# Leaving out the unread bf16 products in the entry of the third stage

## The chip, the core and the metric

One core of a Trainium2 chip runs the whole program. The metric is the device time of one execution in microseconds (us). Five engines work side by side and wait for each other through semaphores: PE (TensorE, matrix products; its weight loads are listed apart as PEld), DVE (VectorE), ACT (ScalarE), POOL (GpSimd) and SP (SyncE, which issues the transfers here). The profile also lists the clock that TensorE was granted: 1.00 is 2.4 GHz, 0.50 is 1.2 GHz.

## What is computed

Sixteen sequences of 256 tokens with 128 features pass through six residual blocks:

```python
x = x + 0.5 * _L0_ffn_ref(_layernorm(x), ...)   # local attention and gated FFN, depth 2
x = x + _L0_attn_ref(_layernorm(x), ...)        # relative-position attention, 8 heads
x = x + 0.5 * _L0_ffn_ref(_layernorm(x), ...)   # the local block again, same weights
x = x + 0.5 * _L1_ffn_ref(_layernorm(x), ...)   # 64 experts, the best 8 of each token
x = x + _L1_attn_ref(_layernorm(x), ...)        # state space layer
x = x + 0.5 * _L1_ffn_ref(_layernorm(x), ...)   # the experts again
```

The change lies in the third of them. One pass of its local attention begins so:

```python
h = shift_token(x)
qkv = h @ wqkv
q, k, v = jnp.split(qkv, 3, axis=-1)
q = l2norm(q) * qs
k = l2norm(k) * ksc
q, k = rotary_xpos(q, k)
o = local_attention(q, k, v)
```

## The kernel before

The tokens go in eight groups of two sequences (512 tokens). Each group passes three stages: the first holds the first local block, the second the attention with relative positions, the third the second local block. The later half of the network runs beside them for the group before, as a guest (`Beside`): the experts beside the first and the third stage, the state space layer beside the second. Groups 1 to 6 are a hardware loop, groups 0 and 7 are written out ahead of it and behind it. The order on each engine is the order in which the program issues its instructions; nothing reorders it, and an engine that waits holds up all that is queued behind it.

`LocalFfn.run` issues a local block. It makes four passes (two layers times two sequences). The first sequence's projection, pass 0, has nothing to run beside it, and is called the entry here. On PE it has five steps k (`project_tensor`). Steps 0 to 2 make two products each with `wqkv` (L1473): queries, keys and values of two tiles of 128 tokens. ACT copies them out (L1494, L1499) and squares them (L1502). DVE sums the squares (L1526), multiplies by the rotary tables (L1512 to L1514), adds the keys (L1534) and scales them (L1538). POOL makes the inverse norms with `pow` (L1545), adds the queries (L1547) and scales them (L1551). Steps 3 and 4 each transpose one tile's keys and queries back (L1480), four products for each; the keys' wait for L1538, the queries' for L1551. ACT copies the transposed tiles (L1505). Then the attention begins: scores of the first two groups of heads (L1569 puts in the mask, L1573 multiplies), DVE's maxima (L1670), ACT's exponentials (L1648), and the projection of the second sequence between them (L1473 again).

A third stage's entry (`entered`) has more in it. The state space layer's last product (L740) runs after step 1, and after step 2 the experts' norm: the product with `centre_w` (L364), ACT's square (L380), and the product with `mean_w` (L367). Group 0's third stage has no state space layer or experts beside it yet, so these are missing there.

`keep_busy` (L143) issues products of a bf16 identity with the bf16 mask, 128 by 512, into bank 3. Nobody reads them before the bank is written again, and no semaphore is raised. In an entry 8 of them follow step 2 (in a third stage: after L367), 14 follow step 3, none step 4:

```python
if self.entered and k in self.Q0_AT:
    beside.tensor(pe, upto=self.Q0_AT[k])
if k >= 2:
    keep_busy(self.nc, self.b, 3, (8, 14, 0)[k - 2])
```

Another 12 stand in `norm_block` (L1285), ahead of the first group's first entry. First stages of later groups have no entry of their own (`carry`): their pass 0 is projected within the third stage before (`ahead`).

Of the kernel before, what the change touches and what calls it, by code (L numbers as in the profile page):

```python
# [142 lines left out]
def keep_busy(nc, b, spare, n):  # L143

    for _ in range(n):
        nc.tensor.matmul(bank(b, spare), b.ident_bf[:], b.mask_bf[:, 0:128].unsqueeze(1).broadcast_to([128, 4, 128]), start=True, stop=True)
# [1257 lines left out]
class LocalFfn:  # L1404
# [419 lines left out]
    def due(self, slot, r):  # L1824
        shares = self.CARRIED if self.carry else self.AHEAD if self.entered else self.FIRST
        n = shares[slot]
        if slot == 0:
            return n.get(r, 0)
        return (r + 1) * n // self.ROUNDS - r * n // self.ROUNDS

    def run(self, beside, transfers):
        due, R, carry, ahead = self.due, range(self.ROUNDS), self.carry, self.ahead

        def project(queue, step, i, r, at):
            if r in at:
                step(queue, i, at[r])

        with self.nc.Block() as block:
            @block.tensor
            def _(pe):  # L1840
                if carry:
                    carry.tensor(pe)
                else:
                    for k in range(5):
                        self.project_tensor(pe, 0, k)
                        if k == 1 and self.tail:
                            self.tail.tensor(pe)
                        if k == 2 and self.tail:
                            self.tail.tensor_done(pe)
                        if self.entered and k in self.Q0_AT:  # L1850
                            beside.tensor(pe, upto=self.Q0_AT[k])
                        if k >= 2:
                            keep_busy(self.nc, self.b, 3, (8, 14, 0)[k - 2])
                for r in R:
                    self.attend_tensor(pe, 0, r)
                    if carry and r == 0:
                        carry.tensor_done(pe)
                    project(pe, self.project_tensor, 1, r, self.PROJECT_AT)
                    beside.tensor(pe, due(0, r))
                for r in R:  # L1860
                    self.attend_tensor(pe, 1, r)
                    project(pe, self.mix_tensor, 0, r, self.MIX_AT)
                    beside.tensor(pe, due(1, r))
                for r in R:
                    project(pe, self.project_tensor, 2, r, self.PROJECT_AT)
                    project(pe, self.mix_tensor, 1, r, self.MIX_AT)
                    if ahead:
                        ahead.entry_tensor(pe, self, r)
                    beside.tensor(pe, due(2, r))
                for r in R:  # L1870
                    self.attend_tensor(pe, 2, r)
                    project(pe, self.project_tensor, 3, r, self.PROJECT_AT)
                    beside.tensor(pe, due(3, r))
                for r in R:
                    self.attend_tensor(pe, 3, r)
                    project(pe, self.mix_tensor, 2, r, self.MIX_AT)
                    beside.tensor(pe, due(4, r))
                for r in R:
                    if ahead:
                        project(pe, ahead.ffn.project_tensor, 0, r, self.PROJECT_AT)  # L1880
                    project(pe, self.mix_tensor, 3, r, self.MIX_AT)
                    beside.tensor(pe, due(5, r))
# [230 lines left out]
```

## Time and profile before

| what | value |
|---|---|
| median of three runs | 4749.59 us (4748.66 to 4750.04) |
| the profiled execution | 4749.3 us |
| its span, first to last instruction | 4747.2 us |
| PE busy | 3981.9 us (84%) |
| DVE / ACT / POOL busy | 2996.4 / 2767.4 / 2068.3 us (63 / 58 / 44%) |
| mean granted TensorE clock | 0.943 |

All times in rows are microseconds from the span's start. A row of the timeline merges like instructions that follow one another: its start, how long the row lasted, engine, line, operation, tiles, shape and count; in brackets how long the engine was idle before it, and what ended the wait. A PE row's length holds the run-out of its last product, so the next row on PE can begin before it has ended. An fp32 product stands as two records, a few records are missing. Busy shares are means over stages with different limits, so a step is read from its own stretch.

### The profile page before, as it was taken

The page shows a single profiled execution, that of the slowest core. Times are in us where ns is not written, and L with a number is a line of the kernel's source. Part 1 is how long each engine was busy: PE and PEld are TensorE (multiplying, and loading weights), DVE is VectorE, ACT ScalarE, POOL GpSimd, SP SyncE. Part 2 cuts the span into 40 slices and gives each one's busy share as a digit, 9 for nine tenths or more (in the row PEclk, how much of TensorE's full clock was granted, in tenths as well). Part 3 has the DMA queues.
Part 4 walks back from the last instruction along what each step waited for, and adds up shares of the span by engine and source line. Part 5 has one row for each costly group of instructions (what it writes and reads, how often), then busy time and mean ns, then how long its engine had stood idle before and what let it go on. Part 6 is the DMA issues. An engine that isn't in the chain of part 4 may idle for free. (4 is left out here: it accounts for less than half of the span.)

```text
span 4747.2 us, 54512 instructions
## 1 busy us (share of the span) xinstructions
PE 3981.9 (84%) x17140; PEld 2417.0 (51%) x17140; DVE 2996.4 (63%) x5727; ACT 2767.4 (58%) x6174; POOL 2068.3 (44%) x1349
## 2 busy tenths in 40 slices
PE   6888898888888888888987989878888888888877
PEld 4446554555445554455544555445554555545423
DVE  4436657666576674766657666666757666576564
ACT  3566557555576555665665655756557555575432
POOL 2213345444264441753436435454435444265344
PEclk9998999999999999999999999999999999999889
DMA  3020013111131111210121101311113111131122
GB/s 105 5 87 1 26 47 125 35 40 44 39 120 40 36 50 63 87 53 26 59 90 59 53 30 56 110 39 52 33 43 125 35 40 44 39 118 48 49 80 81
DMA packets 188825, 274.03 MB, mean 58 GB/s; under 512 B 23448, under 2 KB 102900, under 8 KB 188532
## 3 DMA queue, kind: packets, MB, share of 16 engines
q1 hardware_dynamic: 186340, 268.72, 17.6%
q8 instruction: 148, 2.42, 0.2%
q10 hardware_dynamic: 2192, 1.70, 0.1%
q14 instruction: 145, 1.19, 0.1%
HBM read 215.54 MB, written 54.79 MB: 57 GB/s over the span
## 5 line engine op out<-in xcount | busy, mean ns | idle before, releaser
L621 POOL TENSOR_TENSOR work<-work 128x512 f32<-128x512 f32 x512 | 666.9, 1303 | 1216.5 <-DVE work L681 1129.0
L1545 POOL TENSOR_TENSOR work<-work,minus_half 128x8 f32<-128x8 f32 x256 | 473.7, 1864 | 542.5 <-DVE work L1528 539.4
L681 DVE SCALAR_TENSOR_TENSOR work<-work,psum 128x512 f32<-128x512 f32 x528 | 362.0, 686 | 420.3 <-ACT work L613 419.5
L1648 ACT ACTIVATE work<-psum,work 128x128 f32<-128x128 f32 (+1 forms) x1024 | 391.5, 396 | 385.6 <-DVE work L1670 385.2
L589 PE MATMUL psum<-work,w_up 128*128 128x512 f32 x1024 | 546.0, 616 | 64.3 <-DVE work L681 60.4
L613 ACT ACTIVATE work<-psum 128x512 f32<-128x512 f32 x528 | 315.4, 598 | 434.1 <-PE psum L589 427.1
L595 PE MATMUL psum<-work,w_down 128*128 128x512 f32 x1024 | 541.7, 612 | 3.3 <-POOL work L621 3.3
L1473 PE MATMUL psum<-wqkv,xn 128*128 128x512 f32 x768 | 389.4, 634 | 56.1 <-PEq L404 39.4
L1613 PEld LDWEIGHTS psum<-work 128*128 128x128 f32 x3072 | 392.4, 199 | 61.6 <-issue 48.4
L1613 PE MATMUL psum<-work 128*128 128x64 f32 x3072 | 415.5, 280 | 9.2 <-ACT work L1635 8.6
L1602 PE MATMUL psum<-ident,work 128*128 128x128 f32 x1536 | 250.4, 288 | 147.0 <-ACT work L1648 112.5
L984 DVE TENSOR_TENSOR_SCAN work<-work,psum 128x256 f32<-128x256 f32 x512 | 323.2, 673 | 64.5 <-issue 36.7
L1602 PEld LDWEIGHTS psum<-ident,work 128*128 128x128 f32 x1536 | 188.1, 147 | 338.3 <-ACT work L1648 231.5
L595 PEld LDWEIGHTS psum<-work,w_down 128*128 128x128 f32 x1024 | 196.8, 194 | 255.0 <-issue 212.2
L1670 DVE TENSOR_REDUCE work<-psum 128x2 f32<-128x384 f32 (+1 forms) x384 | 212.3, 594 | 130.1 <-PE psum L1573 130.1
L1734 PE MATMUL psum<-sq,w 128*128 128x256 f32 (+1 forms) x768 | 214.8, 421 | 75.9 <-DVE sq L1795 55.9
L922 POOL TENSOR_TENSOR pair<-pair,work 128x1024 f32<-128x1024 f32 x112 | 263.7, 2354 | 8.8
L906 POOL TENSOR_TENSOR work<-work,rows 128x1024 f32<-128x1024 f32 x32 | 75.5, 2360 | 432.0 <-DVE work L984 431.9
L589 PEld LDWEIGHTS psum<-work,w_up 128*128 128x128 f32 x1024 | 182.7, 194 | 152.9 <-DVE work L681 86.8
L1505 ACT COPY work<-psum 128x512 f32<-128x512 f32 x256 | 139.6, 588 | 192.3 <-PE psum L1480 192.3
L1473 PEld LDWEIGHTS psum<-wqkv,xn 128*128 128x128 f32 x768 | 142.4, 200 | 209.9 <-issue 160.6
L1499 ACT COPY work<-psum 128x512 f32<-128x512 f32 x256 | 148.5, 596 | 167.3 <-PE psum L1473 166.8
(237 smaller groups left out, 8501.8 us busy)
## 6 DMA issues: line engine op xcount, KB each, us to landing
work<-expert_weight_rows SPq DMA_DIRECT2D x1024, 128.0 KB, 2.9
position_scores<-work SPq DMA_DIRECT2D x64, 768.0 KB, 3.5
work<-position_scores SPq DMA_DIRECT2D x64, 512.0 KB, 3.8
work<-state_readout_rows SPq DMA_DIRECT2D x72, 256.0 KB, 4.3
rows<-state_readout_rows SPq DMA_DIRECT2D x32, 256.0 KB, 3.9
sq<-state_readout_rows SPq DMA_DIRECT2D x24, 256.0 KB, 4.2
rows<-in_L_attn_q SPq DMA_DIRECT2D x8, 256.0 KB, 3.6
expert_weight_rows<-work SPq DMA_DIRECT2D x16, 128.0 KB, 2.3
```

The costliest lines, as they stand in the source:

```text
L589: nc.tensor.matmul(UP, b.w_up[:, p * 128:(p + 1) * 128], self.xn, start=True, stop=True).then_inc(self.up, 1)
L595: nc.tensor.matmul(SUM, b.w_down[:, q], self.gate_h[q % 3], start=q == 0, stop=False).then_inc(self.down, 1)
L613: nc.scalar.activation(self.tanh_h[p % self.turns][0:rows], bank(b, self.ups[p % self.turns])[0:rows], ACT.Tanh, scale=0.5).then_inc(self. ...
L621: pool.tensor_tensor(h, h, self.weights[p % self.SLOTS], ALU.mult).then_inc(self.gated, 1)
L681: v.scalar_tensor_tensor(out=self.gate_h[p % 3][0:rows], in0=self.tanh_h[p % self.turns][0:rows], scalar=1.0, in1=bank(b, self.ups[p % sel ...
L922: pool.tensor_tensor(self.sums, self.sums, self.state_pairs[n % self.turns], ALU.add).then_inc(self.added, 1)
L984: ins = v.tensor_tensor_scan(self.state_pairs[i // 2 % self.turns][:, i % 2, at], self.decays[i % 2][:, at], drive[:, at], 0.0, ALU.mult, ...
L1473: nc.tensor.matmul(out, b.xn[:, at:at + 128], b.wqkv[:, l, part * INNER:(part + 1) * INNER], start=True, stop=True).then_inc(self.projecte ...
L1545: pool.tensor_tensor(half, half, b.minus_half[:].broadcast_to([128, LH]), ALU.pow).then_inc(self.inv_norm, 1)
L1602: ins = nc.tensor.transpose(bank(b, 2)[:, n * 128:(n + 1) * 128], flat[:, n * 128:(n + 1) * 128], b.ident[:])
L1613: ins = nc.tensor.matmul(bank(b, 3)[:, head * LD:(head + 1) * LD], self.probs_t[m % 2][:, n * 128:(n + 1) * 128], self.v_sb[i % 2][:, c, h ...
L1648: ins = self.nc.scalar.activation(out[:, x, -n:] if t else out[:, x], self.scores(m)[:, x], ACT.Exp, bias=self.neg_max[i % 2][:, slot:slot ...
```

## The change

In entries of third stages `keep_busy` is no longer called. The first group's entry in its first stage, which is not `entered`, keeps both sets.

```diff
                         if self.entered and k in self.Q0_AT:
                             beside.tensor(pe, upto=self.Q0_AT[k])
-                        if k >= 2:
+                        if k >= 2 and not self.entered:
                             keep_busy(self.nc, self.b, 3, (8, 14, 0)[k - 2])
```

Nothing else is issued otherwise: DVE, ACT, POOL and SP have the same instructions in the same order. On PE three places change, in the third stage of group 0, of the loop's body and of group 7, the same way in each. In the loop's body PE issues before, from the first projections of the entry to the first scores (`ident_bf` and `mask_bf` are the unread products, `ident` the transposes):

```order
L1473 MATMUL psum<-wqkv,xn 128x512 x4
L740 MATMUL psum<-work,ssm_out_w 128x512 x2
L1473 MATMUL psum<-wqkv,xn 128x512 x2
L364 MATMUL psum<-x_late,centre_w 128x512
L367 MATMUL psum<-work,mean_w 128x512
L146 MATMUL psum<-mask_bf,ident_bf 128x512 x8
L1480 MATMUL psum<-ident,work 128x128 x8
L146 MATMUL psum<-mask_bf,ident_bf 128x512 x14
L1480 MATMUL psum<-ident,work 128x128 x8
L1569 MATMUL psum<-mask_bf,ident_bf 128x512 x2
L1573 MATMUL psum<-work 128x128 x8
```

and now, at the same place:

```order
L1473 MATMUL psum<-wqkv,xn 128x512 x4
L740 MATMUL psum<-work,ssm_out_w 128x512 x2
L1473 MATMUL psum<-wqkv,xn 128x512 x2
L364 MATMUL psum<-x_late,centre_w 128x512
L367 MATMUL psum<-work,mean_w 128x512
L1480 MATMUL psum<-ident,work 128x128 x16
L1569 MATMUL psum<-mask_bf,ident_bf 128x512 x2
L1573 MATMUL psum<-work 128x128 x8
```

The 22 unread products are gone, and the two tiles' transposes follow L367 directly; each half of them still waits for its own semaphore.

## Rows read from the trace of the kernel before

**Rows 1.** The page's head: the span.

```profile
span 4747.2 us, 54512 instructions
```

**Rows 2.** PE timeline, a third-stage entry in the loop, up to the next projection.

```profile
1432.70 3.19 PE L146 MATMUL psum<-mask_bf,ident_bf 128*128 128x512 bf16 x14
1436.18 0.63 PE L1480 MATMUL psum<-ident,work 128*128 128x128 f32 x4 [0.30 <-DVE work L1538]
1437.08 0.63 PE L1480 MATMUL psum<-ident,work 128*128 128x128 f32 x4 [0.27 <-POOL work L1551]
1438.39 0.61 PE L1569 MATMUL psum<-mask_bf,ident_bf 128*128 128x512 bf16 x2 [0.68 <-ACT work L1505]
1438.92 1.16 PE L1573 MATMUL psum<-work 64*128 64x128 f32 x16
1440.02 1.98 PE L1473 MATMUL psum<-wqkv,xn 128*128 128x512 f32 x4
```

**Rows 3.** Timeline of POOL and ACT in the same entry.

```profile
1435.57 1.37 POOL L1551 TENSOR_TENSOR work<-work 128x512 f32<-128x512 f32 x1
...
1440.91 0.37 ACT L1648 ACTIVATE work<-psum,work 128x128 f32<-128x128 f32 x1 [2.58 <-DVE work L1670]
...
1442.29 1.08 ACT L1499 COPY work<-psum 128x512 f32<-128x512 f32 x2
```

**Rows 4.** The instructions of line 146: duration ns min/median/max, first and last start.

```profile
L146 PE MATMUL psum<-mask_bf,ident_bf x210: 379/379/634, 31.9 to 4282.6; 128*128 128x512 bf16 x105
```

**Rows 5.** Timeline of another loop entry, POOL's last step and the first scores.

```profile
2573.90 1.04 POOL L1551 TENSOR_TENSOR work<-work 128x512 f32<-128x512 f32 x1
...
2576.62 0.60 PE L1569 MATMUL psum<-mask_bf,ident_bf 128*128 128x512 bf16 x2 [0.73 <-ACT work L1505]
```

**Rows 6.** First group's entry, PE by stretches: length, busy (records), granted clock, DMA.

```profile
45.60:48.98 3.38, 0.63 (x4) 1.00 1.03 241
48.98:52.40 3.42, 3.41 (x10) 0.50 1.11 218
```

**Rows 7.** PE timeline of the same entry, the first tile's query transposes.

```profile
48.99 1.09 PE L1480 MATMUL psum<-ident,work 128*128 128x128 f32 x4 [1.62 <-POOL work L1551]
```

**Rows 8.** PE timeline, one shape of score product, twice in one stage.

```profile
1447.63 0.92 PE L1573 MATMUL psum<-work 64*128 64x192 f32 x8
...
1459.64 1.65 PE L1573 MATMUL psum<-work 64*128 64x192 f32 x8
```

**Rows 9.** First projections of two third-stage entries, PE by stretches as in rows 6.

```profile
847.90:851.10 3.20, 3.20 (x4) 0.50 0.31 84
851.20:856.50 5.30, 5.30 (x13) 1.00 0.00 0
...
327.40:332.20 4.80, 4.80 (x6) 0.50 0.19 55
```

**Rows 10.** A stretch that is mostly transposes: PE by stretches, and its timeline.

```profile
369.85:373.20 3.35, 3.35 (x19) 0.50 0.01 2
373.30:376.00 2.70, 2.40 (x22) 1.00 0.00 0
```

**Rows 11.** PE timeline of that stretch, the longest row.

```profile
370.05 1.92 PE L1480 MATMUL psum<-ident,work 128*128 128x128 f32 x8
```

**Rows 12.** Some 15 us behind the scores of two entries, PE by stretches.

```profile
1455.30:1468.90 13.60, 13.13 (x56) 0.50 0.21 68
2591.95:2598.70 6.75, 5.90 (x28) 0.50 0.00 0
```

**Rows 13.** PE timeline, the same later scores in those two stages.

```profile
1492.83 0.49 PE L1569 MATMUL psum<-mask_bf,ident_bf 128*128 128x384 bf16 x2
...
2626.53 0.49 PE L1569 MATMUL psum<-mask_bf,ident_bf 128*128 128x384 bf16 x2
```

**Rows 14.** All engines over whole groups of the loop, first scores to first scores.

```profile
3719.80:4285.85 566.05, 485.56 (x2126) 298.00 (x2126) 375.27 (x712) 345.96 (x772) 263.72 (x170) 0.95 0.18 57
sum 3415.85, PE 2916.58 PEld 1787.59 DVE 2252.00 ACT 2075.79 POOL 1581.93; mean PE 486.10 PEld 297.93 DVE 375.33 ACT 345.96 POOL 263.66
```

## The prediction

> **What bounds the kernel now.** Whole-kernel shares say little about an edit that touches 20 us of each group, so I read three views of the entry: PE's timeline, those of POOL and ACT beside it, then the granted clock by stretches. All sums are made against the profiled execution, 4749.3 us: its span of 4747.2 us [rows 1] and 2.1 us around it. The median of the runs, 4749.59 us, lies 0.3 us higher, and the forecast is put on that.
>
> PE's timeline of a loop entry [rows 2] shows 14 unread products from 1432.70 on, lasting 3.19 us, then two sets of four transposes. Both waited: 0.30 us for DVE's keys, 0.27 us for POOL's queries. POOL's last step ends at 1435.57 + 1.37 = 1436.94 [rows 3], and the query transposes begin at 1437.08. So here POOL sets the time, and the unread products only fill PE's wait. Behind the transposes a single chain follows: ACT's copy, the scores at 1438.39 (PE waited 0.68 us for that copy), DVE's maxima, ACT's exponentials at 1440.91, before which ACT was idle for 2.58 us [rows 2, 3]. Nothing else was ready for ACT, so a late score makes everything after it late.
>
> **What the change removes.** Line 146 has 210 records [rows 4]. Twelve stand in the norm and 22 in the first group's entry; the other 176 are eight third stages times 22, and these go. Nothing is added and no wait is new. DVE, ACT, POOL and SP keep their order, so no transfer moves.
>
> **Part 1, PE time given back.** The first tile's transposes can come some 1.7 us earlier, but the attention needs the second tile's too, which wait for POOL as before: worth nothing, as long as POOL's chain covers it. The 14 products behind them were in the way in only two of the eight entries, where the clock was low under the first set. In one, POOL ends at 2573.90 + 1.04 = 2574.94 and the scores start at 2576.62, 1.68 us later [rows 5]; in the entry of rows 2 and 3 that distance is 1438.39 - 1436.94 = 1.45 us. The gain is 0.23 us in each of the two, about -0.5 us in all. Without the unread products the clock under the first set no longer matters.
>
> **Part 2, the clock.** Those products were also the only thing that kept PE working through these waits. Take them out of rows 2 and PE has, from the first tile's transposes (some 1430.2 to 1431.1) to the scores at 1438.39, only eight records of transposes: 7.3 us with about 1 us of work. What PE's clock does after such a stretch stands in the first group's entry: in 3.38 us PE was busy for 0.63 us, with four transposes between two waits, and the stretch after it ran at 0.50, that is 1.2 GHz [rows 6]. That happened although the first set of unread products had run just before. The second set then filled the rest of that low stretch, which lasted 3.42 us. I expect the clock to fall in all eight entries, before the second tile's transposes or during them.
>
> What it costs per entry, chain link by chain link:
> - The query transposes take 1.09 us at 1.2 GHz [rows 7], 0.63 us at 2.4 [rows 2]: +0.46 us. The key transposes have 0.9 us of room before the queries are ready: nothing.
> - The scores. One shape of the product, 64 by 192, x8, takes 0.92 us at full clock and 1.65 at half, a factor of 1.79 [rows 8]. The first scores take from 1438.39 to 1438.92 + 1.16 = 1440.08, 1.69 us [rows 2]; by that factor 3.03 us: +1.34 us.
> - The next projection. At the start of the eight entries PE worked at half clock for 3.2 us (the first row, full clock behind it) to 5.0 us (the last, from 327.3 to 332.3) before the clock came back [rows 9]. Counted from the scores' start, that leaves 0.2 to 2.0 us of the projection at half clock, a loss of 0.1 to 0.9 us. The second of its outputs is done at 1442.00 [rows 2], and ACT copies it in the second half of 1442.29 + 1.08, so from 1442.83 [rows 3]: 0.83 us of room. I take nothing.
>
> So a score chain comes 1.8 us late. Eight of them make 14.4 us, less 0.5 us: **+13.9 us**, 4749.59 + 13.9 = **4763.5 us** (+0.29%).
>
> The bounds. If the clock returns as soon as 3.2 us after the query transposes have begun, only about 1.4 us of the scores is slow, which loses 1.4 x 0.79 / 1.79 = 0.62 us: 1.08 us per entry, 8.2 us in all, 4757.8. If it stays low through the whole projection, 1.98 us grow by 1.79 to 3.54, 1.56 us more, of which 0.83 is hidden: 2.53 us per entry, 19.8 in all, 4769.4. I stay between them, nearest to the entries' own rows.
>
> **A rule against the trace.** In a stretch that started at 1.2 GHz, PE did 19 records in 3.35 us without a gap; one row of eight transposes alone takes 1.92 us of it [rows 10, 11]. Right after it the clock was 2.4 GHz. So here transposes help to bring the clock back, and the lower bound is a real case. The Trainium skill, "TensorE: Matmul & The Clock Gate" (Part 4, PE-mode transpose), says the opposite: transposes do not count as work for the clock gate in the same way as other products. By that rule the transposes ahead of the scores would do nothing for the clock, and the sum would be the upper bound, 4769.4, against my 4763.5. The trace disagrees in rows 10 and 11, though these are fp32 and the page measured bf16, so the rule keeps a small chance.
>
> **The rivals.**
> - *The low clock moves on* (4777). Some 15 us behind the scores, where PE waits again, the clock falls in every entry. In one of the six loop entries that stretch lasted 13.60 us, in another 6.75 us [rows 12]. The same later scores then begin 1492.83 - 1438.39 = 54.44 us after the first, against 2626.53 - 2576.62 = 49.91 [rows 2, 5, 13]: 4.5 us lost, and still lost 25 us after the clock was back. (This also speaks for lateness being kept.) If the shift by 1.8 us lets this happen in three more entries, it costs 13.6 us more: 4777.1. It decides by where the wait falls against the moment at which the clock is set.
> - *The clock holds* (4749, no change). If it stays up through the gap, or is back before the query transposes start, only part 1 is left: 4749.59 - 0.5 = 4749.1. For it: in rows 2 no dip shows in spite of earlier waits. Against it: rows 6. It decides in the 7.3 us before the scores.
> - *The later dips shrink* (4744, not slower). A group takes 3415.85 / 6 = 569.31 us on average, the fastest 566.05 [rows 14], with the same work. If the shift gave the six loop groups the fastest one's pattern of low clock, that would return 6 x 3.26 = 19.6 us, and 4763.5 - 19.6 = 4743.9. It decides at the dip of rows 12 and the ones behind it. That all six move the same good way is not likely.
> - *The page's rule holds* (4769.4): transposes count for nothing.
>
> That the products stay in after all can't be: the order of PE's instructions shows them gone.
>
> **How the numbers follow.** The forecast's case, 4757.8 to 4769.4, gets 0.58; the low clock moving on 0.14; the clock holding 0.12; shrinking dips 0.11; the page's rule 0.05. Slower by over 0.2% means over 4759.1, about what a measurement of this kernel can tell from no change (9.5 us). The forecast's case lies above that except for its lowest part: 0.53, and with 0.14 and 0.05 that is 0.72. Faster by over 0.2%, under 4740.1, is only the far end of shrinking dips without the score's full lateness: 0.03. The rest, 0.25, is no change. The range of 8 in 10 takes in the clock that holds at its lower end and the low clock moving on at its upper: 4748 to 4780.
>
> **What would show it.** In the changed profile, right or wrong: line 146 has 34 records left; in the eight entries the granted clock is 0.50 over the query transposes (1.09 us instead of 0.63) and the first scores (about 3.0 us instead of 1.69); POOL's last step to the exponentials, 1440.91 - 1436.94 = 3.97 us now, grows to about 5.8; loop groups last some 571 us. The forecast is wrong if that distance stays near 4.0 us, if it grows but the next stage starts no later, or if the groups differ mostly far behind the entry.

## The result and the profile after

The changed kernel takes 4768.15 us (median of six runs, 4761.88 to 4775.17), the kernel before, run beside it, 4747.74 us (4742.48 to 4750.04). The ratio is 1.0039, with a 95% interval of 1.0023 to 1.0056: slower by 0.39%, some 20 us (10.9 to 26.6), against the 13.9 us forecast. The profiled execution took 4770.17 us, 20.9 us more than the one of before (4749.3 us), and so did its span:

```profile
span 4768.1 us, 54160 instructions
```

Line 146 has lost its 176 records; the 34 that are left stand in the first group's norm and entry (compare [rows 4]):

```profile
L146 PE MATMUL psum<-mask_bf,ident_bf x34: 379/380/634, 34.2 to 56.4; 128*128 128x512 bf16 x34
```

PE's timeline in the entry that answers to [rows 2], one loop pass as there, from the first tile's transposes on:

```profile
1434.43 1.36 PE L1480 MATMUL psum<-ident,work 128*128 128x128 f32 x8
...
1439.71 1.09 PE L1480 MATMUL psum<-ident,work 128*128 128x128 f32 x4 [3.92 <-DVE work L1538]
...
1441.95 1.09 PE L1480 MATMUL psum<-ident,work 128*128 128x128 f32 x4 [1.15 <-POOL work L1551]
...
1443.72 1.03 PE L1569 MATMUL psum<-mask_bf,ident_bf 128*128 128x512 bf16 x2 [0.68 <-ACT work L1505]
1444.68 2.08 PE L1573 MATMUL psum<-work 64*128 64x128 f32 x16
1446.69 2.99 PE L1473 MATMUL psum<-wqkv,xn 128*128 128x512 f32 x4
...
1449.52 1.00 PE L575 MATMUL psum<-centroids_t,work 128*128 128x64 f32 x8
```

The same stretch with the granted clock (columns as in [rows 6]):

```profile
1431.00:1438.50 7.50, 2.41 (x11) 1.00 0.00 0
1438.60:1444.70 6.10, 3.15 (x12) 0.50 0.00 0
1444.80:1448.70 3.90, 3.90 (x19) 0.50 0.00 0
1448.80:1462.00 13.20, 8.50 (x44) 1.00 0.01 1
```

PE works for 1.36 us on the first tile, then waits 3.92 us for DVE where 14 unread products used to run. The clock is at 1.2 GHz when the second tile's transposes come (1.09 us each instead of 0.63), and stays there through both score rows: from 1443.72 to 1444.68 + 2.08 = 1446.76 is 3.04 us, where before it was 1.69 us. It is back only 5 us after the scores have begun, so most of the next projection runs slowly too, 2.99 us instead of 1.98.

The other engines in that entry, which answer to [rows 3]:

```profile
1440.77 1.04 POOL L1551 TENSOR_TENSOR work<-work 128x512 f32<-128x512 f32 x1
...
1447.59 0.37 ACT L1648 ACTIVATE work<-psum,work 128x128 f32<-128x128 f32 x1 [3.92 <-DVE work L1670]
...
1449.72 0.59 ACT L1499 COPY work<-psum 128x512 f32<-128x512 f32 x1 [0.16 <-PE psum L1473]
...
1450.56 0.42 DVE L652 TENSOR_TENSOR work<-psum,expert_bias 128x256 f32<-128x256 f32 x1 [2.48 <-PE psum L575]
...
1460.70 1.01 DVE L1670 TENSOR_REDUCE work<-psum 128x2 f32<-128x384 f32 x2
```

and DVE's two rows of the entry before:

```profile
1442.88 0.42 DVE L652 TENSOR_TENSOR work<-psum,expert_bias 128x256 f32<-128x256 f32 x1 [1.47 <-PE psum L575]
...
1453.02 1.01 DVE L1670 TENSOR_REDUCE work<-psum 128x2 f32<-128x384 f32 x2
```

All distances below are measured from the end of POOL's last step (here 1440.77 + 1.04 = 1441.81; before, 1436.94). The change leaves that step where it was: it ends 20.4 to 20.7 us behind the start of the entry's first projection before, 20.4 to 20.9 after (19.4 in group 0 in both). To ACT's first exponential: 5.78 us, before 3.97; all eight entries read 5.77 or 5.78. To DVE's routing (L652, which takes each token's best experts from the affinities that PE makes in L575): 8.75, before 5.94. To the maxima of the next, wide scores (L1670): 18.89, before 16.08. So 1.81 us are lost to the exponentials, and one more microsecond between them and the routing; from L652 to the wide maxima nothing more is lost, 10.14 us in both, because DVE works there without a gap. Over the seven entries with experts the distance to the wide maxima goes from 16.15 to 19.00 us on average, in group 0's from 11.37 to 13.19: 7 x 2.85 + 1.82 = 21.8 us, beside the 20.9 us between the spans. So close an agreement is partly luck: the same sum makes 14.1 us for the kernel without the first set below, and its profiled span is only 3.2 us longer than that of before. Single executions of the kernel before lie up to 21.5 us apart (4738.36 to 4759.91 us).

The waits say the same in sums. Those behind L1573, before and after:

```profile
  DVE work L1670: 130.1, 98
```

```profile
  DVE work L1670: 149.8, 101
```

and behind L575, before and after:

```profile
  DVE work L652: 22.7, 16
```

```profile
  DVE work L652: 31.6, 16
```

DVE waits 19.7 us longer for scores, and 8.9 us longer for the affinities.

### The profile page after: what moved, and what is told of

It reads as the page before. It is cut to its first block and busy times, and to the rows that moved or that the text cites. A ratio compares the mean times of both kernels' runs of the same rounds, so it can differ in the third digit from the quotient of the medians.

```text
span 4768.1 us, 54160 instructions
## 1 busy us (share of the span) xinstructions
PE 3968.0 (83%) x16964; PEld 2411.8 (51%) x16964; DVE 2998.3 (63%) x5727; ACT 2770.1 (58%) x6174; POOL 2066.3 (43%) x1349
## 5 line engine op out<-in xcount | busy, mean ns | idle before, releaser
L1670 DVE TENSOR_REDUCE work<-psum 128x2 f32<-128x384 f32 (+1 forms) x384 | 212.5, 595 | 149.8 <-PE psum L1573 149.8
```

## The experiments

Each time below is compared with that of the kernel before on the same chip. The entries are those of one profiled execution of each kernel.

**Each set alone.**

```diff
# e1_second_set
-keep_busy(self.nc, self.b, 3, (8, 14, 0)[k - 2])
+keep_busy(self.nc, self.b, 3, ((0, 14, 0) if self.entered else (8, 14, 0))[k - 2])
# e2_first_set
-keep_busy(self.nc, self.b, 3, (8, 14, 0)[k - 2])
+keep_busy(self.nc, self.b, 3, ((8, 0, 0) if self.entered else (8, 14, 0))[k - 2])
```

> Third-stage entries keep the 14 unread products after step 3 and lose only the 8 after step 2. Clock theory: the long empty stretch lies between the first tile's transposes and the scores, the 14 fill 3.0 of its 7.3 us, so the clock stays at 2.4 GHz in at least five of the eight entries; there the distance from POOL's last step to the exponentials is 3.97 us as before. Time within 8 us of before (4740 to 4756). Rival, each set is worth its share of the products: the distance lies between 3.97 and 5.78 everywhere, some 8 to 13 us over before.

Measured: 4764.3 us, ratio 1.0037 (1.0022 to 1.0052). The clock was up over the scores in two entries only, and even there it had been low just before. The distance to the exponentials is 3.97 and 4.36 us there, 5.32 to 5.35 in four entries, 5.78 in two. My expectation missed: the second set does not hold the clock by itself. (The profiled execution was the fastest of the six, 4752.49 us, so others may have kept the clock in fewer entries.) Three entries by stretches, from POOL's last step to about the exponentials:

```profile
864.90:868.80 3.90, 3.15 (x24) 1.00 0.02 4
1433.40:1438.60 5.20, 4.42 (x24) 0.67 0.01 3
2004.80:2010.50 5.70, 4.91 (x23) 0.50 0.01 3
```

In the first row the clock is up over the scores, because its fall had come earlier, under the 14 products: 0.50 from 857.9 to 861.2. The third was low throughout. The second stands between them because the clock fell in it, behind the transposes and at the start of the scores (1434.81):

```profile
857.90:861.20 3.30, 3.21 (x12) 0.50 0.00 0
...
1425.00:1434.70 9.70, 6.28 (x32) 1.00 0.00 0
1434.90:1438.10 3.20, 3.20 (x19) 0.50 0.02 5
```

So it matters when in the entry the clock falls. The two sets are not independent either. Without the 8 products ahead of them the 14 begin 5.97 us before POOL's step ends, where in [rows 2] it is 4.24, and PE then waits 2.03 us for the keys instead of 0.30. This run does not separate fewer products from the same products at an earlier time:

```profile
1427.39 3.19 PE L146 MATMUL psum<-mask_bf,ident_bf 128*128 128x512 bf16 x14
1432.60 0.63 PE L1480 MATMUL psum<-ident,work 128*128 128x128 f32 x4 [2.03 <-DVE work L1538]
```

> Third-stage entries keep the 8 after step 2 and lose the 14 after step 3. Clock theory: from the first tile's transposes to the scores PE has only eight records of transposes again, so the clock falls in at least six of the eight entries, the distance is 5.8 us there, and the time is 12 to 25 us over before, like the change. Rival, the first set is what holds the clock: distance 3.97 us, time like before.

Measured: 4770.71 us, ratio 1.0048 (1.0034 to 1.0062). The distances are 5.32 to 5.38 us in three entries and 5.77 or 5.78 in five: the clock was low over the scores in all eight, where I expected at least six; the 5.8 us that I expected with it came in five, because in the other three the query transposes still ran at full clock. The first set alone is worth next to nothing; of these kernels (before, after and these two) only the one with both sets keeps the clock up over the scores in all eight. The rival that each set is worth its share of the products fits neither.

**The products at their places, but narrow.**

```diff
# e3_narrow, third-stage entries only
-nc.tensor.matmul(bank(b, spare), b.ident_bf[:], b.mask_bf[:, 0:128].unsqueeze(1).broadcast_to([128, 4, 128]), start=True, stop=True)
+nc.tensor.matmul(bank(b, spare)[:, 0:64], b.ident_bf[:], b.mask_bf[:, 0:64], start=True, stop=True)
```

> Third-stage entries have all 22 unread products at their places, but 64 columns wide instead of 512: the instructions, their order and their weight loads stay, an eighth of the work does. Clock theory: like the change, distance 5.8 us in all eight entries, 15 to 25 us over before. Rival, the instructions' presence matters (PE's queue, the order, the weight loads): distance 3.97 us, time like before.

Measured: 4762.45 us, ratio 1.0032 (1.0018 to 1.0045), the distance 5.77 or 5.78 us in all eight entries, as with the change. DVE's wait behind the scores (its line numbers are 6 higher in this kernel) is that of the change, not that of before:

```profile
  DVE work L1676: 148.3, 101
```

What the removed products gave was work for PE, not an order or an instruction that stands in a queue. In time this kernel lies 15.3 us over before (8.5 to 21.4), while the sum of its entries, made as above, is 22.2 us; that sum is no exact measure of the time.

**Transposes as the filling.** Do transposes count as work for the clock? Here each unread product becomes two unread fp32 transposes of the same length together:

```diff
# e7_transposes, third-stage entries only
-for _ in range(n):
-    nc.tensor.matmul(bank(b, spare), b.ident_bf[:], ..., start=True, stop=True)
+for m in range(2 * n):
+    nc.tensor.transpose(bank(b, spare)[:, m % 4 * 128:(m % 4 + 1) * 128], b.ident[:], b.ident[:])
```

> The kernel before with each unread bf16 product of the third-stage entries replaced by two unread fp32 transposes of the identity into the same bank, of the same length together (2 x 0.107 us instead of 0.213). If transposes count as work for the clock, as the stretch at 369.85 us suggests: the clock holds as before, distance from POOL's last step to the exponentials 3.97 to 4.3 us in at least six of eight entries, time within 8 us of before. If they do not: distance 5.8 us in nearly all entries, 14 to 25 us over before.

Measured: 4744.6 us, ratio 0.9997 (0.9983 to 1.001): no change. The distance is 3.97 us in five entries, 4.24, 4.37 and 5.01 in the others; the 5.01 comes at full clock, from keys that DVE had ready late. One entry on PE's timeline (a transpose stands as one record), and the stretch of its scores with the clock:

```profile
3132.72 1.91 PE L152 MATMUL psum<-ident 128*128 128x128 f32 x16
3134.47 1.04 PE L1486 MATMUL psum<-ident,work 128*128 128x128 f32 x8
3135.34 3.22 PE L152 MATMUL psum<-ident 128*128 128x128 f32 x28
3138.40 0.60 PE L1486 MATMUL psum<-ident,work 128*128 128x128 f32 x4
3140.23 0.63 PE L1486 MATMUL psum<-ident,work 128*128 128x128 f32 x4 [1.24 <-POOL work L1557]
```

```profile
3140.10:3144.00 3.90, 3.09 (x24) 1.00 0.00 0
```

From 3132.72 to the scores PE does nothing but transposes, and the clock holds. In the entry with 4.24 us it had fallen under the first of them (they begin at 4269.73) and came back while PE still did nothing else, before the scores at 4278.84:

```profile
4270.30:4273.50 3.20, 3.20 (x17) 0.50 0.00 0
4273.70:4284.00 10.30, 9.57 (x76) 1.00 0.00 0
```

The rule of the Trainium skill that the prediction weighed ("TensorE: Matmul & The Clock Gate", Part 4) does not hold for these fp32 transposes; the measurement decides. Nothing here shows what bf16 transposes would do.

**Where the lateness beyond the scores comes from.** The affinities stand behind the second sequence's first projection on PE. In both kernels, first the changed one and then the one of before, they were moved ahead of it:

```diff
 self.attend_tensor(pe, 0, r)
+if self.entered and r == 0:
+    beside.tensor(pe, due(0, r))
 project(pe, self.project_tensor, 1, r, self.PROJECT_AT)
-beside.tensor(pe, due(0, r))
+if not (self.entered and r == 0):
+    beside.tensor(pe, due(0, r))
```

> The changed kernel with one step moved: in the third stage PE issues the experts' affinities (L575) ahead of the second sequence's first projection instead of behind it. Theory (the lateness I left out): the projection runs at half clock, the affinities wait behind it on PE, and DVE's routing starts late by 2.9 us instead of 1.8; with the affinities first, POOL's last step to DVE's routing (L652) falls from 8.9 us to 6.3 to 7.0, and the second scores' maxima come 0.5 to 2 us earlier per group, 3 to 14 us in all against the change. Rival, the extra lateness is ACT's second copy alone: the routing starts earlier, but the maxima and the time stay as with the change or get later by up to 1 us per group.

Measured: 4764.46 us, ratio 1.0035 (1.0022 to 1.0048), not to be told from the change. The routing begins 6.89 us after POOL's step in six of seven entries (8.6 to 9.3 with the change), as the theory said; but the wide maxima come at 19.8, 0.8 us later than with the change, as the rival said. (The profiled execution was the slowest of the seven, 4784.68 us.) DVE's and ACT's rows show why:

```profile
2032.78 0.42 DVE L652 TENSOR_TENSOR work<-psum,expert_bias 128x256 f32<-128x256 f32 x1 [0.62 <-PE psum L575]
...
2036.29 0.58 ACT L1499 COPY work<-psum 128x512 f32<-128x512 f32 x1 [1.12 <-PE psum L1473]
...
2036.91 1.06 ACT L1502 ACTIVATE work<-work 128x1024 f32<-128x1024 f32 x1
...
2038.06 1.22 DVE L1526 TENSOR_REDUCE work<-work 128x16 f32<-128x1024 f32 x1 [2.86 <-ACT work L1502]
```

DVE is through with the routing's first part and waits 2.86 us for ACT's square, which waits for the projection. The clock also came back later, behind the projection:

```profile
2026.10:2036.50 10.40, 9.72 (x37) 0.50 0.00 0
```

So both chains need PE soon after the scores, and moving one lets the other be late.

> The kernel before with the affinities (L575) ahead of the second sequence's first projection in the third stage, at full clock. If DVE's routing behind the affinities sets the time of the second scores' maxima, as I now think for the change: routing 1.3 to 1.9 us earlier after POOL's last step (4.0 to 4.7 us instead of 5.94), second maxima 0.5 to 1.0 us earlier (23.4 to 23.9 instead of 24.4), 3 to 7 us in all, hardly more than a measurement can tell. Rival, ACT's chain (second copy, square) binds as closely: routing earlier, maxima unmoved or later, time within 5 us of before.

Measured: 4738.57 us, ratio 0.9978 (0.9965 to 0.999): faster than both kernels. The routing begins at 4.38 us instead of 5.94 and follows the maxima without a wait, the wide maxima come at 15.48 us on average instead of 16.15 (those that the expectation puts at 24.4 come at 23.7). That is 0.67 x 7 = 4.7 us from the entries, of which group 0's entry, where there are no affinities, gives back 0.9 in this execution; the measured gain is 4.7 to 16.6 us, and the rest of it is not placed.

```profile
3145.73 1.29 DVE L1670 TENSOR_REDUCE work<-psum 128x4 f32<-128x512 f32 x2 [5.42 <-PE psum L1573]
3146.93 0.41 DVE L652 TENSOR_TENSOR work<-psum,expert_bias 128x256 f32<-128x256 f32 x1
...
3150.31 1.22 DVE L1526 TENSOR_REDUCE work<-work 128x16 f32<-128x1024 f32 x1 [0.96 <-ACT work L1502]
```

At full clock, then, DVE's routing does set the wide maxima, and an affinity product that comes late on PE makes them late. Of the 1.56 us by which the routing comes earlier, the maxima keep only 0.63: DVE now waits 0.96 us for ACT's square, so ACT's chain lies close behind.

**More filling.** Two tries to improve on the kernel before: fill the next wait, some 12 us behind the scores, and fill the norm's wait in the entry as well.

```diff
# e6_before_dip_filled and e8_before_more: first pass's rounds
 beside.tensor(pe, due(0, r))
+if self.entered and r == 2:
+    keep_busy(self.nc, self.b, 6, 14)
# e8_before_more: entry, between the norm's products
-beside.tensor(pe, upto=self.Q0_AT[k])
+beside.tensor(pe, upto=1)
+keep_busy(self.nc, self.b, 3, 10)
+beside.tensor(pe, upto=self.Q0_AT[k])
```

> The kernel before with 14 more unread products (into bank 6, which is free there) in the next wait of the third stage, behind the second sequence's third projection, where PE waits 3.2 us for the exponentials and the clock falls some 15 us behind the scores. If that fall is what makes the later scores late (4.5 us for 6.8 us more of low clock): the low stretch of 6.8 to 13.6 us goes in at least six of eight groups, 15 to 35 us faster than before. Rival: the clock falls at the next wait instead, or the DVE chain sets the pace there anyway: within 10 us of before.

> The kernel before with both: the 14 products of the dip-filling experiment, and 10 more in the entry between the two products of the experts' norm, where PE waits 2.4 us for the square. If the entry's clock falls (two of eight before) start in that wait, the distance is 3.97 us in all eight entries, 0.5 us in all; with the dip filled 15 to 35 us faster than before. Rival: the dip returns elsewhere, within 10 us of before.

Measured: 4748.57 us, ratio 1.0008 (0.9996 to 1.0019), and 4746.29 us, ratio 0.9996 (0.9985 to 1.0008): no change, both rivals right. In the first of them the fall comes later: 25.1 to 27.2 us after POOL's step in five of the seven groups with experts, against 17.0 to 18.4 in six of the seven before. In one of the groups of that kernel the scores began at 1997.5; the filled wait keeps its clock, and the low stretch comes 23.8 us behind the scores, instead of the 16.9 and 15.3 of [rows 12]:

```profile
2012.80:2021.10 8.30, 5.43 (x42) 1.00 0.01 2
2021.30:2028.00 6.70, 6.67 (x26) 0.50 0.42 131
```

With the norm's wait filled too, all eight entries read 3.97 us; the clock falls under the first set were worth the 0.5 us of part 1, too little for the times to show. But in four of the seven groups the clock then fell 11 us after POOL's step, before the wait that was to be filled, and again at 28.

## Why the prediction was right, point by point

- *Part 1*: POOL's chain sets the entry's time in both kernels, as I said. The 0.5 us could not appear, because the clock is low over all the scores now; the kernel with more filling shows it, 4.21 and 4.20 us brought to 3.97.
- *Part 2, the clock falls in all eight entries*: the query transposes and the scores ran at 0.50 in all eight. That the work of the removed products is the cause is shown by the narrow products (same instructions, same loss) and by the transposes (other instructions, no loss in time).
- *The price to the exponentials*, 0.46 + 1.34 = 1.80 us: measured 1.81 in the entry shown, for the transposes 0.46, for the two score rows 1.35. POOL's step to the exponentials was to grow to about 5.8; it is 5.78.
- *The next projection, of which I took nothing, is the term that was mis-sized.* I set its loss of 0.1 to 0.9 us against 0.83 us of room at ACT's second copy, and looked for no other consumer behind it on PE. There is one: the affinities (L575), for which DVE's routing waits, and DVE has no gap from there to the wide maxima. Measured there: 2.85 us late instead of 1.8, so one microsecond in each of seven groups. The loss was also larger than 0.1 to 0.9 us: from the projection's start to the affinities PE took 1.82 us before and 2.69 to 3.39 after, because the clock came back 4.8 to 6.2 us behind the scores' start, where I had counted 3.2 to 5.0. With the term the sum is 21.8 us, without it 13.9; the median moved by 20.4. The interval of the times (10.9 to 26.6 us) holds both sums; it is the rows that decide. ACT's room did not hold either: its second copy waited 0.16 us in the entry shown. The bound I gave for a clock that stays low through the whole projection, 2.53 us, was about the right size, for the wrong consumer.
- *The rivals.* The clock that holds fell with the profile. The case of the Trainium skill's rule came nearest in time (4769.4), but its mechanism is refuted for these transposes, so the nearness is chance. That the low clock moves on, or that the later dips shrink, is seen in single groups only. The long low stretch of [rows 12], with its 4.5 us, hits one group of the loop before (POOL's step to the later maxima 40.69 us, 35.5 to 36.4 in the others) and one after (44.06, against 38.8 to 39.3). I had also read these rows too simply. In the seven groups with experts the fall lies 9.5 to 17 us behind the scores, not some 15 in each. And in the group of the long stretch the clock fell a second time, so the 4.5 us belong to both stretches, and the clock was back for good 17 us before the later scores, not 25:

```profile
1472.40:1475.70 3.30, 3.30 (x13) 0.50 0.20 70
```

- *Lateness is kept*, for the most part: at the last maxima of the stage the seven groups are 2.2 us late on average (162.66 us after POOL's step instead of 160.44), of 2.85 at the wide ones. The six loop groups took 3429.45 / 6 = 571.6 us each, as forecast (571), 2.3 more than in [rows 14]; that the difference to 2.85 lies in the later low stretches is likely, but not shown.

```profile
sum 3429.45, PE 2906.15 PEld 1783.06 DVE 2254.39 ACT 2077.96 POOL 1580.11; mean PE 484.36 PEld 297.18 DVE 375.73 ACT 346.33 POOL 263.35
```


## What to carry to other kernels

Work that nobody reads can be what keeps TensorE's clock up through a wait; before taking it out, find every wait around it and price the products behind them at half clock. When one engine runs late, list everything that is queued behind the late instruction and follow each consumer to the next meeting point: the room of the nearest consumer says nothing of the others. Filling one wait only pays if the work behind it would have been on the path and the clock does not fall at the next wait instead.

## What was not expected of the hardware

- Both sets are needed. With the second alone the clock was low over the scores in six of eight entries, with the first alone in all, though each fills the wait next to it. In part this is a matter of time: without the first set the second runs 1.7 us earlier.
- Eight products of 128 by 512 and 14 more hold the clock, the same 22 at 64 columns do not (5.78 us in all eight entries), and 44 fp32 transposes do.
- A fall that is prevented can come back at the next wait: some 8 us later in the dip-filling experiment, in five groups of seven, with no time gained, although PE ran that much longer at 2.4 GHz in the group shown.
- The kernel before spreads more than its first three runs showed: in 35 runs from 4738.36 to 4759.91 us, 0.45%. Even in one profile of it the next fall of the clock lies 10.9 to 18.4 us after POOL's step from group to group. That this makes the spread is likely, but not shown. A claim of a few microseconds needs many runs.
